# Cross-attention and a mixture of experts: the routing weight travels with each token and is applied where the expert's result leaves PSUM

**Trace summary.** How to read it: one execution, slowest core, us unless ns; L and a number is a source line. 1 busy time by engine, 2 the same in 40 slices (tenths; PEclk the granted TensorE clock), 3 DMA queues, 4 the chain that set the end, 5 groups by cost and what they waited for, 6 DMA issues and landing times.

```text
span 526.3 us, 13329 instructions
## 1 busy us (share of the span) xinstructions
PE 504.9 (96%) x3949; PEld 430.2 (82%) x3949; DVE 347.6 (66%) x1071; ACT 330.1 (63%) x828; POOL 281.4 (53%) x462
## 2 busy tenths in 40 slices
PE   6999999999999999998999999999999999989996
PEld 6999999999997888887878778777778877867784
DVE  4466788898876758643555656555556565288997
ACT  5677777777876442133667656665657752199994
POOL 2000488888888888860366666666656667300000
PEclk9899999999999999999999999999999999999999
DMA  6366577766654249524565666666666653489894
GB/s 202 103 205 205 173 251 216 225 208 215 202 168 149 104 133 215 180 90 116 138 178 175 189 178 192 176 180 178 177 183 187 193 161 110 161 336 334 321 341 165
DMA packets 65956, 100.16 MB, mean 190 GB/s; under 512 B 9856, under 2 KB 52864, under 8 KB 65792
## 3 DMA queue, kind: packets, MB, share of 16 engines
q1 hardware_dynamic: 48976, 60.22, 39.2%
q0 software_dynamic: 12672, 35.14, 18.3%
q10 hardware_dynamic: 4240, 3.97, 2.3%
HBM read 55.64 MB, written 43.65 MB: 189 GB/s over the span
## 4 chain that ended last, share of the span: by engine, by line
PE 44%; SPq 23%; POOL 8%; issue 7%; ACT 7%; DMA 6%; DVE 4%; POOLq 0%; ACTq 0%; DVEq 0%
PE bank L797 21%; SPq L410 11%; SPq L402 7%; ACT arena L756 6%; POOL sent L473 5%; SPq L412 4%; PE bank L1089 4%; PE bank L975 3%; PE bank L1006 3%; PE bank L992 3%; PE bank L1117 3%; DMA arena<-returned 2%; POOL returned L506 2%; PE bank L1085 1%; PE bank L857 1%
## 5 line engine op out<-in xcount | busy, mean ns | idle before, releaser
L506 POOL DMA_INDIRECT returned<-arena,back x136 | 131.1, 964 | 90.3 <-DVE back L1591 51.5
L473 POOL DMA_INDIRECT sent<-rows,slot x128 | 131.6, 1028 | 81.5 <-DVE slot L1331 54.4
L1089 PE MATMUL bank<-w_gu,arena 128*128 x416 | 83.7, 338 | 2.1 <-ACT arena L684 2.0
L1547 DVE TENSOR_TENSOR arena<-bank,arena 128x192 f32<-128x192 f32 x68 | 24.2, 356 | 67.5 <-ACT arena L690 66.1
L690 ACT ACTIVATE arena<-bank 128x192 f32<-128x192 f32 x68 | 22.4, 329 | 73.5 <-PE bank L1117 66.2
L1089 PEld LDWEIGHTS bank<-w_gu,arena 128*128 128x128 f32 x416 | 65.7, 190 | 2.5 <-issue 2.5
L712 ACT COPY hnt<-w_gu 128x384 f32 x128 | 55.6, 509 | 0.0
L756 ACT ACTIVATE arena<-arena,combine 128x256 f32<-128x256 f32 x128 | 52.7, 506 | 3.7 <-DMA arena<-returned 3.6
L797 PE MATMUL bank<-hnt_rounded,ws_hi 128*128 128x512 f32 x160 | 48.9, 397 | 1.1 <-DVE act_t L1231 1.1
L797 PE MATMUL bank<-w_hi_all,att_split 128*128 128x256 f32 x256 | 49.0, 294 | 0.0
L1562 DVE COPY arena<-bank 128x512 f32<-128x512 f32 x68 | 46.4, 682 | 3.8 <-PE bank L1117 3.7
(11 more groups left out here) (210 smaller groups left out, 1077.1 us busy)
## 6 DMA issues: line engine op xcount, KB each, us to landing
arena<-returned SPq DMA_DIRECT2D x16, 1024.0 KB, 6.0
loaded<-sent SPq DMA_DIRECT2D x104, 132.0 KB
w_gu<-w_gate_up SPq DMA_DIRECT2D x32, 192.0 KB
sent<-rows SPq DMA_DIRECT2D x4, 1056.0 KB, 6.1
loaded<-sent SPq DMA_DIRECT2D x128, 33.0 KB
resid<-x SPq DMA_DIRECT2D x16, 256.0 KB, 3.5
att_plain<-ctx_t SPq DMA_DIRECT2D x16, 256.0 KB, 4.0
out<-resid ACTq DMA_DIRECT2D x7, 512.0 KB, 3.8
```

The source lines that it names most:

```text
L473: pool.indirect_dma_start(out=sent, out_offset=bass.IndirectOffsetOnAxis(ap=slot[:, 2 * b + j, k:k + 1], axis=0), in_=rows[:, u, j, :], in ...
L506: pool.indirect_dma_start(out=returned, out_offset=bass.IndirectOffsetOnAxis(ap=back[:, t:t + 1], axis=0), in_=down_e[u][:, s, :], in_offs ...
L1089: last = pe.matmul(view[:, s, :], rows_t[:, s, c, :], w_gu[:, c, bass.ds(e[s - 2 + len(e)], 1), :] .rearrange("p e f -> p (e f)"), start=( ...
```

**Old kernel.**

| | before |
|---|---|
| time, median of 3 | 524.0 us (522.23 to 524.78) |
| profiled execution | 527.99 us, span 526.3 us |
| PE busy | 504.9 us (96%) |
| DVE busy | 347.6 us (66%) |
| ACT busy | 330.1 us (63%) |
| POOL busy | 281.4 us (53%) |

**Reference program.**

```python
def _L0_ffn_ref(hidden_states, router_weight, w_gate, w_up, w_down, sw_gate, sw_up, sw_down, sgate_w):
    ...
    x = hidden_states.reshape(-1, h)
    T = x.shape[0]
    logits = x @ router_weight.T
    probs = jax.nn.softmax(logits.astype(jnp.float32), axis=-1)
    topv, topi = jax.lax.top_k(probs, TOP_K)
    topv = topv / jnp.sum(topv, axis=-1, keepdims=True)
    ...
    combine = jnp.zeros((T, E), probs.dtype).at[jnp.arange(T)[:, None], topi].add(topv)
    g = jnp.einsum('th,ehf->etf', x, w_gate)
    u = jnp.einsum('th,ehf->etf', x, w_up)
    act = jax.nn.silu(g) * u
    out = jnp.einsum('te,etf,efh->th', combine, act, w_down)
    shared = jax.nn.silu(x @ sw_gate) * (x @ sw_up) @ sw_down
    out = out + jax.nn.sigmoid(x @ sgate_w) * shared
    return out.reshape(b, s, h)

# on the whole: x = x + attention(layernorm(x), ctx); x = x + ffn(layernorm(x))
```

**Change tried.** The four softmax weights of a token are computed block by block inside the pipeline, in four small VectorE operations and one ScalarE exponential, and are written into the row that is scattered, which grows from 264 to 268 words. The last two blocks' weights are finished behind the pipeline. Among the experts, the operations that pick a row's return slot pick its weight too, and VectorE's copy of a down result becomes two multiplications by that weight, one for each tile of the pair. In the drain the ScalarE multiplications are gone, and a fold waits for the loaded rows themselves; in the first group of the drain the folds come before the shared sums are added.

```diff
-ROW = D + 2 * TOP
+ROW = D + 3 * TOP
 RING = 6
...
         gate_den = sb("gate_den", [P, tiles])
-        top_val = sb("top_val", [P, tiles, 8])
+        top_val = [sb(f"top_val{n}", [P, 2, 8]) for n in range(2)]
         top_idx = [sb(f"top_idx{n}", [P, 2, 8], U32) for n in range(2)]
         pause = [sb(f"pause{n}", [P, 24]) for n in range(4)]
-        top_diff = sb("top_diff", [P, tiles, TOP])
-        top_sum = sb("top_sum", [P, tiles])
-        combine = sb("combine", [P, tiles, TOP])
+        top_exp = sb("top_exp", [P, 2, 2, TOP])
+        top_sum = sb("top_sum", [P, 2, 2])
         iota_e = sb("iota_e", [P, EXPERTS])
...
         meant = sb("meant", [P, 4, TOP])
-        meant_no = sb("meant_no", [P, 4, TOP])
-        back_to = sb("back_to", [P, 4])
+        meant_both = sb("meant_both", [P, 4, 2, TOP])
+        back_to = sb("back_to", [P, 4, 4, 2])
         back = sb("back", [P, slot_tiles], I32)
...
         DVE_CONSTS = 2
-        MARK = {"padded": 7, "diffs": 8, "ends": 12, "from": 31, "gate_den": 35}
+        MARK = {"padded": 7, "ends": 11, "from": 30, "gate_den": 32}
+        LATE_WEIGHTS = 2
...
                 wait(pool, "named_ready", b + 1)
+                wait(pool, "weights_ready", b + 1)
                 wait(pool, "slot_ready", b + 1)
...
                 wait(act, "hn_ready", b + 1)
-                act.copy(rows[:, b % RING, :, D + TOP:ROW], place_no[:, 2 * b:2 * b + 2, :]) \
+                act.copy(rows[:, b % RING, :, D + 2 * TOP:ROW], place_no[:, 2 * b:2 * b + 2, :]) \
                     .then_inc(S["numbered"], 1)
...
                                ACT.Identity, bias=one[:, :]).then_inc(S["named_ready"], 1)
+            def top_exps(b, count):
+                wait(act, "top_diff_ready", b + count)
+                act.activation(top_exp[:, b % 2:b % 2 + count, :, :], top_exp[:, b % 2:b % 2 + count, :, :], ACT.Exp) \
+                    .then_inc(S["top_exp_ready"], count)
...
                     inverse_roots(n)
+                if there(n - 4) and n - 4 < blocks - LATE_WEIGHTS:
+                    top_exps(n - 4, 1)
                 if n == blocks:
...
-            split_hn_hi(2)
-            act.wait_ge(S["route_dve"], MARK["diffs"])
-            act.activation(combine[:, :, :], top_diff[:, :, :], ACT.Exp).then_inc(S["route_act"], 1)
+            top_exps(blocks - LATE_WEIGHTS, LATE_WEIGHTS)
+            wait(act, "logits_ready", blocks)
             act.activation(gate_den[:, GATED:tiles], logits[:, GATED:tiles, EXPERTS], ACT.Exp, scale=-1.0) \
                 .then_inc(S["route_act"], 1)
+            split_hn_hi(2)
...
-            def weight(i):
-
-                act.wait_ge(picked_in[i % YR], 16 * (i // YR + 1))
-                for j in range(2):
-                    for k in range(TOP):
-                        row = picked[i % YR][:, j, k, :]
-                        last = act.activation(row, row, ACT.Identity, scale=combine[:, 2 * i + j, k:k + 1])
-                last.then_inc(S["weighted"], 1)
-
-            stored, scaled = 0, 0
+            stored = 0
             for g in range(BEHIND, groups):
                 for f in range(FB):
                     shared_silu(g, f)
                     if g == BEHIND and f == FB - 1:
                         split_hn_hi(g + 2)
-                    while scaled < weighed_by(g, f):
-                        weight(scaled)
-                        scaled += 1
                     if f == FB - 2:
...
+            def weights_sum(b, count):
+                wait(dve, "top_exp_ready", b + count)
+                wait(dve, "weights_ready", b)
+                dve.tensor_reduce(top_sum[:, b % 2:b % 2 + count, :], top_exp[:, b % 2:b % 2 + count, :, :], AXIS.X,
+                                  ALU.add).then_inc(S["top_sum_ready"], count)
+            def weights_inverse(b, count):
+                wait(dve, "top_sum_ready", b + count)
+                dve.reciprocal(top_sum[:, b % 2:b % 2 + count, :], top_sum[:, b % 2:b % 2 + count, :]) \
+                    .then_inc(S["top_inv_ready"], count)
+            def weights(b, count):
+                wait(dve, "top_inv_ready", b + count)
+                for v in range(b, b + count):
+                    dve.tensor_tensor(rows[:, v % RING, :, D + TOP:D + 2 * TOP], top_exp[:, v % 2, :, :],
+                                      top_sum[:, v % 2, :].unsqueeze(2).broadcast_to([P, 2, TOP]),
+                                      ALU.mult).then_inc(S["weights_ready"], 1)
             for n in range(-2, blocks + 5):
...
                     dve.reciprocal(shared_gate[:, 0:GATED], gate_den[:, 0:GATED]).then_inc(S["first_gates"], 1)
+                if there(n - 5) and n - 5 < blocks - LATE_WEIGHTS:
+                    weights_sum(n - 5, 1)
                 if there(n - 5):
...
                         .then_inc(S["pos_read"], 1)
+                if there(n - 5) and n - 5 < blocks - LATE_WEIGHTS:
+                    weights_inverse(n - 5, 1)
                 if there(n - 4):
                     b = n - 4
                     wait(dve, "logits_ready", b + 1)
                     for j in range(2):
-                        last = dve.max(top_val[:, 2 * b + j, :], logits[:, 2 * b + j, 0:EXPERTS])
+                        last = dve.max(top_val[b % 2][:, j, :], logits[:, 2 * b + j, 0:EXPERTS])
                     last.then_inc(S["top_val_ready"], 1)
                     wait(dve, "top_val_ready", b + 1)
                     wait(dve, "named_ready", b - 1)
                     for j in range(2):
-                        last = dve.max_index(top_idx[b % 2][:, j, :], top_val[:, 2 * b + j, :],
+                        last = dve.max_index(top_idx[b % 2][:, j, :], top_val[b % 2][:, j, :],
                                              logits[:, 2 * b + j, 0:EXPERTS])
                     last.then_inc(S["top_idx_ready"], 1)
+                    wait(dve, "weights_ready", b - 1)
+                    dve.tensor_tensor(top_exp[:, b % 2, :, :], top_val[b % 2][:, :, 0:TOP],
+                                      top_val[b % 2][:, :, 0:1].broadcast_to([P, 2, TOP]), ALU.subtract) \
+                        .then_inc(S["top_diff_ready"], 1)
                 if there(n - 2):
...
                                           ALU.add).then_inc(S["slot_ready"], 1)
+                if there(n - 5) and n - 5 < blocks - LATE_WEIGHTS:
+                    weights(n - 5, 1)
                 if there(n - 2):
...
                                       ALU.subtract), "padded")
+            weights_sum(blocks - LATE_WEIGHTS, LATE_WEIGHTS)
+            weights_inverse(blocks - LATE_WEIGHTS, LATE_WEIGHTS)
             split_hn_lo(2)
-            made_by(dve.tensor_tensor(top_diff[:, :, :], top_val[:, :, 0:TOP],
-                                      top_val[:, :, 0:1].broadcast_to([P, tiles, TOP]), ALU.subtract),
-                    "diffs")
+            weights(blocks - LATE_WEIGHTS, LATE_WEIGHTS)
             wide, narrow = slice(0, whole_tiles), slice(whole_tiles, columns)
...
-            dve.wait_ge(S["route_act"], 2)
-            made_by(dve.tensor_reduce(top_sum[:, :], combine[:, :, :], AXIS.X, ALU.add))
+            dve.wait_ge(S["route_act"], 1)
             late = slice(GATED, tiles)
             n = made_by(dve.tensor_scalar(gate_den[:, late], gate_den[:, late], 1.0, None, ALU.add))
             after(n)
-            n = made_by(dve.reciprocal(shared_gate[:, late], gate_den[:, late]))
-            made_by(dve.reciprocal(top_sum[:, :], top_sum[:, :]), "gate_den")
-            after(made[0])
-            made_by(dve.tensor_tensor(combine[:, :, :], combine[:, :, :],
-                                      top_sum[:, :].unsqueeze(2).broadcast_to([P, tiles, TOP]),
-                                      ALU.mult))
+            made_by(dve.reciprocal(shared_gate[:, late], gate_den[:, late]), "gate_den")
             for g in range(2, EARLY):
...
                 wait(dve, "worked_psum", worked(pair))
-                dve.tensor_copy(down_e[u].rearrange("p s d -> p (s d)"), down_banks[pair % 2][:, :]) \
-                    .then_inc(S["down_ready"], 1)
+                wait(dve, "back_to_ready", pair // 2 + 1)
+                for s in range(2):
+                    last = dve.tensor_scalar(down_e[u][:, s, :], down_banks[pair % 2][:, D * s:D * s + D],
+                                             back_to[:, pair // 2 % 4, 2 * (pair % 2) + s, 0:1], None, ALU.mult)
+                last.then_inc(S["down_ready"], 1)
...
                         dve.wait_ge(tile_in[u + v], 16 * tile_loads(2 * half + v))
-                    wait(dve, "meant_no_ready", half)
+                    wait(dve, "meant_both_ready", half)
                     dve.tensor_tensor(meant[:, :, :], meta[:, :, 0:TOP],
...
                     wait(dve, "back_ready", half)
-                    dve.tensor_tensor(meant_no[:, :, :], meant[:, :, :], meta[:, :, TOP:2 * TOP],
-                                      ALU.mult).then_inc(S["meant_no_ready"], 1)
```

(26 more changed lines are left out.)

**Effect.** Change in run time: -1.3%.

| | before | after |
|---|---|---|
| time, median of 10 | 524.43 us (522.23 to 527.55) | 518.26 us (514.87 to 521.57) |
| ratio to before | | 0.9872, 95% interval 0.9838 to 0.9906 |
| profiled execution | 527.99 us, span 526.3 us | 518.34 us, span 516.5 us |
| DVE busy | 347.6 us | 363.9 us |
| ACT busy | 330.1 us | 281.6 us |

The kernel became 1.3% faster, 6.2 us by the medians. The forecast was 522.5 us in a range of 517.5 to 527.5, and "within 0.5%" was given the highest chance. The time is in the range, 0.8 us above its lower end, and moved the way that was forecast, but four times as far as the 1.5 us of the sum. One timed execution behind this document, of 523.91 us in the third experiment, was in a slower state of the chip and is left out of the ratio there.

The account below looks back on a forecast made before the run. The prediction took the gain from ScalarE's removed work to be bounded by the other engines' idle time in the drain. It summed 524.0 - 3 (drain) + 0.5 (experts) + 1 (blocks) = 522.5 us, range 517.5 to 527.5.

Parts of the forecast that it names:

- within 0.5%: Whole kernel: time stays within 0.5% of before, chance 0.42, against 0.36 for faster and 0.22 for slower.
- the 1.5 us of the sum: Whole kernel: net gain from 524.0 to 522.5 us, with 3 us less and 0.5 and 1 us more.
- the drain: From returned rows' loading to the end: removing ScalarE's 52.7 us gains 3 us, bounded by the other engines' idle time.
- The experts: Expert stage: two multiplications per pair add 9.7 us of VectorE work, mostly absorbed by idle time; 0.5 us allowed.
- The blocks: Block pipeline: added VectorE work fits in, but a later first scatter and disturbed order cost 1 us.
- The strongest way to a slower kernel: Blocks: four VectorE operations hold TensorE up 0.4 us a block, 6.4 us, giving 527.5 us; slower by over 0.5%: 0.22.

Follow-up runs that it names:

- the third experiment: The changed kernel with only VectorE's order in the drain's first group put back (shared sums and split before the two folds): 517.92 us, ratio 0.9861.

**Why the time came out 1.3% lower, and where the forecast fell short.**

**The main cause is the drain.** From the first load of returned rows to the end it takes 65.2 us in place of 70.7. With only the drain changed (and the rows left without their weights), the kernel took 519.8 us (ratio 0.9882, 0.9846 to 0.9918) and its drain 65.2 us, beside 518.26 us (0.9872) for the whole change. With only the front (blocks and experts) changed and the old drain kept, the drain took 70.6 us. All four profiles with the old drain have 70.6 to 71.8 us, all three with the new one 65.2.

**The term that was mis-sized is the drain, put at 3 us and measured at 5.5.** The forecast took ScalarE's 52.7 us of multiplications to be worth only the idle time of the other engines. That principle was right: VectorE's work is 57.8 us before and 57.2 after, and the gain is idle time removed. But the idle time was read from the stretch behind 480 us alone, 1.2 us of TensorE's and the last 5.3, and from the 2.7 us that VectorE waited for ScalarE. Left out was the head of the drain. There VectorE waited 6.15 us for TensorE's shared sums, because they stood in its queue ahead of the first fold. In the kernel before (start, length, line, operation of VectorE; in brackets the idle time before it):

```profile
462.73 1.66 DVE L1257 SCALAR_TENSOR_TENSOR resid<-bank,shared_gate,resid 128x256 f32<-128x256 f32 x4 [6.15 <-PE bank L844]
464.31 1.22 DVE L1225 TENSOR_TENSOR hnt_rounded<-hnt,hnt_rounded 128x1024 fp32r<-128x1024 f32 x1
465.44 1.22 DVE L1660 TENSOR_TENSOR arena<-arena 128x1024 f32<-128x1024 f32 x1
```

The first fold began 9.8 us behind the first load's issue (465.4 against 455.6 us), after the change 5.0 us, when the rows have landed. The wait carried TensorE's name, so it didn't look like a cost of the multiplications, and it hid behind ScalarE: the rows of the first fold were on ScalarE until about 463.8 us (14 multiplications took 5.71 us from 460.56 us on, and a fold needs eight). So with ScalarE's work kept, the new order could have started the first fold only 8.2 us behind the load, in place of 9.8. What comes behind it is late too: loads wait for folds through four buffers, and in the first 20 us from the first load the DMA engines moved 325 GB/s before and 375 after.

**Two parts share it.** With the multiplications gone but the old order kept the drain took 67.7 us. So about 2.9 us come from ScalarE's absence and 2.5 us from the folds being put ahead of the shared sums. The 2.9 us go with the 2.7 that VectorE had waited for ScalarE, so the forecast's 3 us fit the part that it had in view. That fit is in part luck, since the 3 us were guessed from TensorE's idle time of 1.2 and 5.3 us, less what the end keeps, and not taken from that wait. The forecast never priced the order, though the diff shows it: VectorE's wait at the head fell from 6.15 us to the 3.97 until the first rows land. The split rests on one profile of the old order, and two profiles of one and the same old drain lie up to 1.2 us apart (70.6 and 71.8). The new order with the multiplications kept wasn't run. The timed runs (0.9861 with the old order, 0.9872 with the new) can't tell them apart.

**What limits the drain now** is VectorE and TensorE in turn. VectorE is busy for 19.6 us in each 20 us from 20 us behind the first load on, 57.2 us in all, and waits for nobody from its first fold on, 5.0 us behind that load. TensorE is busy for 61.3 of 65.2 us, and the chain that ended last runs through it from 486.4 to 505.9 us and through VectorE for nearly all the rest.

**The experts: 0.5 us was forecast, no cost is seen.** The forecast had 9.7 us more of VectorE's time (412 ns for one copy of 256 columns). Over all 68 pairs the group is busy for 59.0 us in place of 46.4, so 12.6 us more. One multiplication takes 475 ns, but the two of a pair overlap: the trace has 0.87 us for both, against 0.68 for the copy. The Trainium skill, page "Perfetto Trace Analysis", section "Optimizing Scalar/DVE Operations", says that each VectorE operation pays an access overhead, more on PSUM than on SBUF, and that a profiled latency in part overlaps the next instruction; this trace agrees on the overlap, with 2 x 475 ns profiled in 868 ns of busy time. Idle time took in 7.8 of the 12.6 us: VectorE sat idle before its multiplication of gate and up for 58.1 us with the weighting and for 65.9 with the copy put back in one piece (and the rows unweighted). From the first expert tile to the last it took 194.5 us before, 192.9 after, and 192.6 with the copy put back, but this stage differs by up to 8 us between profiles (see the table below), so it shows neither a cost of a microsecond or two nor its absence. The kernel with the copy put back had a median 2.0 us lower than the changed one (516.26 us, 0.9785 to 0.9864), so a cost up to about that size stays possible.

**The blocks: 1 us was forecast, nothing is seen.** From the first transpose of a block's rows to the last it took 145.0 us before (40.9 to 185.9) and 144.9 after (38.2 to 183.1), although VectorE was busy for 80.75 in place of 76.93 us in the same 100 us. The strongest way to a slower kernel, TensorE held up by 0.4 us a block, didn't come about: TensorE stays busy for all of the 100 us. The scatters, whose first was to come later, ran from 57.7 to 231.4 us before (173.7 us) and from 55.2 to 227.1 after (171.9). They became no slower by the wait for the weights; the mean scatter took 1,013 ns in place of 1,028, and 128 x 15 ns are those 1.9 us.

**Where the profiles differ.** The eight profiles agree within 0.2 us on three lengths: 145 us from the first to the last transpose of the blocks' rows, 53.8 us from there to the first transpose of an expert tile, and 21.5 us from the last expert tile to the first load of returned rows. What differs, besides the start, is in this table (us). The waits are TensorE's for tiles loaded from `sent`, matmuls and weight loads together.

| profile of | experts, first to last tile | waits for tiles | drain |
|---|---|---|---|
| before | 194.5 | 15.3 | 70.7 |
| changed | 192.9 | 10.3 | 65.2 |
| only the drain changed | 195.0 | 15.3 | 65.2 |
| only the front changed | 195.9 | 16.9 | 70.6 |
| changed, old order of the folds | 188.0 | 0 | 67.7 |
| changed, plain copy | 192.6 | 8.1 | 65.2 |
| before, rows of 268 words | 192.2 | 6.3 | 71.8 |
| before, second load of `x` earlier | 192.1 | 9.8 | 70.6 |

The changed kernel, the one with only the front changed and the one with the old order have the same expert code and took 192.9, 195.9 and 188.0 us there. So these 8 us aren't the code's; they go with the waits for tiles. Why those differ stays open, and so does whether that belongs to the program or to the single execution; the timed executions of the changed kernel alone spread by 6.7 us (514.87 to 521.57).

**What stays open:** the front alone, with the old drain, measured 0.9941 (0.9914 to 0.9968), 2.7 us less than before, although it adds work. The shorter run of scatters, 1.9 us, appears in the four profiles with the new front and in none of the four with the old one, and rows of 268 words alone don't bring it (173.7 us) nor any time (1.002). The tiles of the experts are loaded earlier by it, but the first of them is transposed 53.8 us behind the blocks with either front, so by then it has gained nothing. Fewer waits for tiles later on could be a gain, but its own profile has the longest of them, 16.9 us. The other candidate is a late start that profiles of the old front show in two of four cases and those of the new front in none of four, worth 2.8 us; against it stands that two kernels with the old front and an early start in the profile took 1.002 and 1.0009 of the time of before. The drain's gain as timed, 5.2 us (519.8 against 525.02), and this one would add up to 7.9 us, more than the 6.2 measured; the intervals, 0.5 to 0.8% wide, leave room for both.

**What to carry to other kernels.**

An engine that is full for 20 of 20 us may be worth far less than its load when the next one is nearly as full: here the loss of 52.7 us of ScalarE's work, with a new order, brought 5.5 us. Look for the idle time of the engines that stay, over the whole stage and above all at its head, where an operation that waits for another engine may stand in the queue ahead of work whose data are nearly there. When work is taken out of a chain, see whether the order behind it was made for that chain: by the profiles the new order brought 2.5 of the 5.5 us.

**What the runs showed that I had not expected.**

The start isn't the same in all profiles, and neither is the experts' stage, by up to 8 us with the same expert code (see the table above). In two of the eight profiles the second load of `x` landed late, VectorE's statistics and then TensorE had to wait, and TensorE's granted clock fell behind its wait. The kernel before, stretches of 4 us (length, busy us of PE, PEld, DVE, ACT, POOL, then granted clock, DMA share, GB/s), with TensorE's wait of 1.82 us before 11.37 us:

```profile
8.00:12.00 4.00, 2.18 (x14) 1.72 (x14) 2.25 (x7) 2.71 (x6) 0.00 (x0) 1.00 0.61 194
12.00:16.00 4.00, 4.00 (x23) 4.00 (x23) 2.67 (x8) 1.50 (x3) 0.00 (x0) 0.57 0.00 1
```

The same stretches of the changed kernel, with a wait of 0.39 us:

```profile
8.00:12.00 4.00, 3.61 (x27) 3.15 (x26) 3.48 (x9) 3.10 (x7) 0.00 (x0) 1.00 0.64 195
12.00:16.00 4.00, 4.00 (x43) 3.76 (x43) 2.89 (x9) 2.42 (x7) 0.00 (x0) 1.00 0.02 4
```

The statistics were 1.2 us late (9.64 against 8.42 us). Then the granted clock was 0.57 on the mean of four microseconds, which means that it stood at the lower of its two levels (1.2 GHz in place of 2.4) for most of them, and what followed in the blocks was 2.8 us late. A wait of TensorE didn't always bring the clock down: in the drain, behind a wait of 1.85 us, it was 0.57 from 462 to 466 us in the profile with the old order of the folds and stayed at 1.00 behind a wait of the same length in the kernel before. Where two profiles are compared, a shift that is there from the first 16 us on is best taken off, and each stage measured from its own first event, before anything else is explained.
